# Row statistics three groups sooner, sources three groups ahead, second weights and shift kept from the first stage

### What does this kernel compute?

```python
# x + gnn(layernorm(x)); inside the gnn the rows are normalised again
x_norm = layer_norm(x, norm_g, norm_b)
out1 = gat_conv(x_norm, src, dst, W1, a_src1, a_dst1, b1, H1, C1, N)   # 4 heads of 192
out2 = gat_conv(out1, src, dst, W2, a_src2, a_dst2, b2, H2, C2, N)     # 2 heads of 96
combined = concatenate([x, out2], axis=-1)
return combined @ Wu + bu

# gat_conv: h = x @ W; s_src = (h * a_src).sum(-1); s_dst = (h * a_dst).sum(-1)
# softmax over the edges that reach a node, of leaky_relu(s_src[src] + s_dst[dst]); weighted sum of h[src]
```

### What was edited?

In the first stage the statistics of rows t + 2 are made in slot 5 of tile t (before: rows t + 1 in slot 0 of tile t), with those of rows 1 ahead of the loop. ScalarE takes the roots of t + 2 behind the copies of t + 1, in slot 7 (before: the roots of t + 1 ahead of slot 0's sources), and makes sources three groups ahead instead of two, in the same ring of four buffers. W2 is loaded by SyncE in the first stage, behind Wu, into a tile that both stages hold; the shift -mean * rstd is made by VectorE tile by tile in the first stage, and its whole-tensor operation at the start of attention, with the semaphore that ScalarE waited for, goes.

```diff
--- before.py
+++ after.py
@@ -126,6 +126,7 @@
         bases = sb("bases", [LISTED, LISTED + 1])
         base_i = sb("base_i", [1, LISTED + 1], I32)
         RING = 4
+        SOURCES = 3
         hot_src = [sb(f"hot_src{b}", [P, CHUNK, P], BF16) for b in range(RING)]
         hot_key = [sb(f"hot_key{b}", [P, CHUNK, KEYS], BF16) for b in range(RING)]
         w1 = sb("w1", [P, KD, D])
@@ -141,6 +142,7 @@
         stats = sb("stats", [P, 2, 6])
         mean_var, rstd = keep["mean_var"], keep["rstd"]
         std = sb("std", [P, 2])
+        x_shift, w2 = keep["x_shift"], keep["w2"]
         again = sb("again", [P, T])
         eps_twice = sb("eps_twice", [P, 1])
 
@@ -227,6 +229,7 @@
                     load_x(t)
                 sp.wait_ge(pairs_ready, PER_TILE)
                 sp.dma_start(wu[:, :, :], a["Wu"][0:D, :].rearrange("(k p) n -> p k n", p=P)).then_inc(wu_in, 16)
+                sp.dma_start(w2[:, :, :], a["W2"].rearrange("(k p) n -> p k n", p=P)).then_inc(keep["w2_in"], 16)
                 sp.wait_ge(zeros_made, 1)
                 for i in range(PAIRS):
                     sp.wait_ge(pairs_ready, (i + 2) * PER_TILE)
@@ -296,18 +299,22 @@
                 for g in range(2):
                     sources(hot_src[g], g, sources_ready, g + 1)
                 roots(0)
+                for g in range(2, SOURCES):
+                    sources(hot_src[g], g, sources_ready, g + 1)
                 take_turned(x0_t[0], 1)
                 for t in range(T):
                     for slot in range(PER_TILE):
                         g = t * PER_TILE + slot
-                        if slot == 0 and t + 1 < T:
-                            roots(t + 1)
-                        if g + 2 < GROUPS:
-                            if g >= 2:
-                                act.wait_ge(pairs_ready, g - 1)
-                            sources(hot_src[(g + 2) % RING], g + 2, sources_ready, g + 3)
+                        if t == 0 and slot == 0:
+                            roots(1)
+                        if g + SOURCES < GROUPS:
+                            if g >= RING - SOURCES:
+                                act.wait_ge(pairs_ready, g - (RING - SOURCES) + 1)
+                            sources(hot_src[(g + SOURCES) % RING], g + SOURCES, sources_ready, g + SOURCES + 1)
                         if slot == 7 and t + 1 < T:
                             take_turned(x0_t[(t + 1) % 2], t + 2)
+                            if t + 2 < T:
+                                roots(t + 2)
                 act.wait_ge(pairs_ready, GROUPS)
 
                 wide = act.value_load(base_i[0:1, LISTED:LISTED + 1], min_val=0, max_val=LISTED)
@@ -466,6 +473,8 @@
                     nc.vector.reciprocal(rstd[:, t, :], std[:, :]).then_inc(dve_step, 1)
                     dve.wait_ge(dve_step, step.up())
                     nc.vector.tensor_tensor(again[:, t:t + 1], std[:, 0:1], rstd[:, t, 1:2], ALU.mult)
+                    nc.vector.scalar_tensor_tensor(out=x_shift[:, t:t + 1], in0=mean_var[:, t, 0:1], scalar=-1.0,
+                                                   in1=rstd[:, t, 0:1], op0=ALU.mult, op1=ALU.mult)
                     if t >= 2:
                         dve.wait_ge(turned, t - 1)
                     nc.vector.tensor_scalar(x0[t % 2][:, :], acc[:, t, :], mean_var[:, t, 0:1], rstd[:, t, 0:1],
@@ -497,14 +506,16 @@
                 dve.wait_ge(x_in[0], 16)
                 measure(0)
                 normalise(0)
+                dve.wait_ge(x_in[1], 16)
+                measure(1)
                 dve.wait_ge(ones_set, 1)
                 for t in range(T):
                     more = t + 1 < T
                     for slot in range(PER_TILE):
                         g = t * PER_TILE + slot
-                        if more and slot == 0:
-                            dve.wait_ge(x_in[t + 1], 16)
-                            measure(t + 1)
+                        if slot == 5 and t + 2 < T:
+                            dve.wait_ge(x_in[t + 2], 16)
+                            measure(t + 2)
                         if g + 2 < GROUPS:
                             key_columns(hot_key[(g + 2) % RING], g + 2).then_inc(keys_ready, 1)
                         if t == 0 and slot == 1:
@@ -590,19 +601,19 @@
         shift_rows = [sb(f"shift_rows{b}", [P, 2, NP]) for b in range(2)]
         weights = [sb(f"weights{b}", [P, NP]) for b in range(RING)]
         EARLY_TILES = 7
-        x_mean, x_rstd = keep["mean_var"], keep["rstd"]
+        x_rstd = keep["rstd"]
         acc, wu, wu_in, b1_wide = keep["acc"], keep["wu"], keep["wu_in"], keep["b1_wide"]
-        x_shift = sb("x_shift", [P, T])
+        x_shift = keep["x_shift"]
         x0, spare = (keep["bd"][:, n * D:(n + 1) * D] for n in range(2))
         b1_w2 = sb("b1_w2", [P, N2])
-        w2 = sb("w2", [P, KD, N2])
+        w2 = keep["w2"]
         a_src2 = sb("a_src2", [P, N2])
         a_dst2 = sb("a_dst2", [P, N2])
         out1_t = [spare.rearrange("p (k n) -> p k n", k=KD), sb("out1_t1", [P, KD, P])[:, :, :]]
         dot = sb("dot_b", [P, 2 * H2, C2])
         banks = ctx.enter_context(nc.psum_tensor("banks_a", [P, 8, 512], F32))
 
-        w2_in = sem("w2_in")
+        w2_in = keep["w2_in"]
         a2_in = sem("a2_in")
         pads_set = sem("pads_set")
         h2_set = sem("h2_set")
@@ -614,7 +625,6 @@
         dots_done = sem("dots_done_b")
         bias_ready = sem("bias_ready")
         bias_out = sem("bias_out")
-        shift_found = sem("shift_found")
         x0_ready = sem("x0_ready_a")
         x0_turned = sem("x0_turned_a")
         x0_out = sem("x0_out_a")
@@ -693,7 +703,6 @@
 
             @block.sync
             def _(sp):
-                sp.dma_start(w2[:, :, :], a["W2"].rearrange("(k p) n -> p k n", p=P)).then_inc(w2_in, 16)
                 sp.dma_start(a_src2[:, :], a["a_src2"].partition_broadcast(P)).then_inc(a2_in, 16)
                 sp.dma_start(a_dst2[:, :], a["a_dst2"].partition_broadcast(P)).then_inc(a2_in, 16)
 
@@ -801,7 +810,6 @@
                             raise_e(L, n)
                     divide(L, L.heads - 1)
 
-                act.wait_ge(shift_found, 1)
                 for t in range(EARLY_TILES):
                     normalise(t)
                     take_x0(t)
@@ -1070,8 +1078,6 @@
                             add_upper(extra[n])
                     invert(L, L.heads - 1)
 
-                nc.vector.scalar_tensor_tensor(out=x_shift[:, :], in0=x_mean[:, :, 0], scalar=-1.0, in1=x_rstd[:, :, 0],
-                                               op0=ALU.mult, op1=ALU.mult).then_inc(shift_found, 1)
                 nc.vector.tensor_scalar(one.src_low[:, :], one.s_src[:, :], SLOPE, None, ALU.mult)\
                     .then_inc(one.low_scaled, 1)
                 nc.vector.tensor_scalar(no_edge[:, :, :], counts[:, :, :], 0.0, NEG, ALU.is_equal,
@@ -2236,6 +2242,9 @@
                 held(graph, "rstd", [P, T, 2])
                 held(graph, "b1_wide", [P, KD, P])
                 held(graph, "wu", [P, KD, D])
+                held(graph, "x_shift", [P, T])
+                held(graph, "w2", [P, KD, H2 * C2])
+                keep["w2_in"] = graph.enter_context(nc.semaphore("w2_in"))
                 keep["wu_in"] = graph.enter_context(nc.semaphore("wu_in"))
                 edges_and_projection(nc, a, keep)
                 held(graph, "no_edge", [P, T, NP], BF16)
```

### Where does the old version spend its time?

How to read it: one execution, slowest core, us unless ns; L and a number is a source line. 1 busy time by engine, 2 the same in 40 slices (tenths; PEclk the granted TensorE clock), 3 DMA queues, 4 the chain that set the end, 5 groups by cost and what they waited for, 6 DMA issues and landing times.

```text
span 1472.4 us, 24330 instructions
## 1 busy us (share of the span) xinstructions
PE 1273.4 (86%) x7040; PEld 1125.4 (76%) x7041; DVE 906.9 (62%) x1793; ACT 503.8 (34%) x1009; POOL 565.5 (38%) x474
## 2 busy tenths in 40 slices
PE   5867786889999698989999993897899999999992
PEld 3433344469999587679999993897899999999992
DVE  5887897978885995658765561244355444444434
ACT  5778881157773285331111110011111111111110
POOL 4000000000000000850027765898888870663872
PEclk9999998999999999799999997799899999999997
DMA  5477400111100000783359957676666762653899
GB/s 202 186 292 293 157 1 22 36 36 37 38 1 1 0 38 19 259 301 120 112 176 405 333 179 251 204 228 209 215 213 226 219 222 84 193 193 129 197 240 312
DMA packets 102550, 242.18 MB, mean 164 GB/s; under 512 B 11665, under 2 KB 45339, under 8 KB 101852
## 3 DMA queue, kind: packets, MB, share of 16 engines
q1 hardware_dynamic: 67388, 136.47, 27.7%
q10 hardware_dynamic: 26784, 73.36, 14.1%
q0 software_dynamic: 8320, 31.63, 7.6%
HBM read 155.22 MB, written 86.19 MB: 164 GB/s over the span
## 4 chain that ended last, share of the span: by engine, by line
PE 41%; DMA 6%; POOL 6%; issue 4%; DVE 1%; POOLq 0%; SPq 0%; DVEq 0%; ACT 0%; ACTq 0%
PE banks L1624 23%; PE banks L1643 11%; POOL w_lo L1494 4%; DMA raw<-in_gWu 4%; PE banks L1611 3%; PE banks L1578 2%; POOL w_hi L1478 2%; PE banks L1632 1%; DMA base_dram<-y 1%; DMA raw<-in_gWd 1%; PE banks L1596 1%; DMA w_hi<-y_dram,place_i 1%; DMA y_dram<-y 0%; PE banks L1587 0%; POOL w_hi L1542 0%
## 5 line engine op out<-in xcount | busy, mean ns | idle before, releaser
L1494 POOL TENSOR_TENSOR w_lo<-raw,w_hi 128x768 fp32r<-128x768 f32 x162 | 301.7, 1862 | 173.9 <-PE banks L1624 89.6
L1624 PE MATMUL banks<-w_hi,x_hi 128*128 (+1 forms) x828 | 298.1, 360 | 49.6 <-POOL w_lo L1494 45.0
L1748 ACT CAST x_hi<-banks 128x384 fp32r<-128x384 f32 x140 | 67.2, 480 | 660.5 <-issue 202.3
L1624 PE MATMUL banks<-w_lo,x_hi 128*128 (+1 forms) x828 | 285.3, 345 | 0.0
L1624 PE MATMUL banks<-w_hi,x_lo 128*128 (+1 forms) x828 | 284.9, 344 | 0.0
L1624 PEld LDWEIGHTS banks<-w_hi,x_hi 128*128 128x128 f32 x828 | 160.6, 194 | 51.8 <-issue 50.4
L896 PEld LDWEIGHTS banks_a<-h,weights 128*128 128x128 f32 x1200 | 181.3, 194 | 21.4 <-DVE weights L1043 16.6
L896 PE MATMUL banks_a<-h,weights 128*128 128x194 f32 (+1 forms) x1200 | 184.2, 314 | 15.0 <-DVE weights L1043 14.3
L1624 PEld LDWEIGHTS banks<-w_lo,x_hi 128*128 128x128 f32 x828 | 160.7, 194 | 0.0
L1624 PEld LDWEIGHTS banks<-w_hi,x_lo 128*128 128x128 f32 x828 | 160.2, 193 | 0.1
L1478 POOL TENSOR_SCALAR w_hi<-raw 128x768 fp32r<-128x768 f32 x162 | 146.7, 906 | 3.7 <-DMA raw<-in_sWu 3.7
(11 more groups left out here) (261 smaller groups left out, 2115.1 us busy)
## 6 DMA issues: line engine op xcount, KB each, us to landing
list_dram<-h SPq DMA_DIRECT2D x5, 4656.0 KB, 13.9
x_row<-list_dram ACTq DMA_DIRECT2D x52, 388.0 KB, 3.9
raw<-in_gWg SPq DMA_DIRECT2D x96, 192.0 KB, 2.7
raw<-in_gWu SPq DMA_DIRECT2D x96, 192.0 KB, 3.3
raw<-in_gWd SPq DMA_DIRECT2D x48, 384.0 KB, 3.2
y_dram<-y ACTq DMA_DIRECT2D x48, 384.0 KB, 3.2
y_dram<-h SPq DMA_DIRECT2D x5, 1536.0 KB, 17.2
x_row<-xh_dram ACTq DMA_DIRECT2D x20, 384.0 KB, 3.5
```

The source lines that it names most:

```text
L1494: nc.gpsimd.tensor_tensor(w_lo[:, b, q * D:(q + 1) * D], r, hi.bitcast(F32), ALU.subtract).then_inc(piece_cut, 1)
L1624: last = nc.tensor.matmul(ps[:, 0:I], rows[b][:, k, :], piece(buffer, w, k, which * I, I), start=(k == 0 and m == 0), stop=(k == KD - 1 an ...
L1748: nc.scalar.copy(x_hi[b][:, 3 * part:3 * part + 3, :], ps_x[:, 0:I]).then_inc(x_hi_ready, 1)
```

### What were the times without the change?

| | us |
|---|---|
| time, median of 3 (lowest to highest) | 1470.18 (1469.99 to 1480.69) |
| the profiled execution's own time | 1474.23 |
| its span | 1472.4 |
| TensorE busy | 1273.4 (86%) |
| VectorE busy | 906.9 (62%) |
| ScalarE busy | 503.8 (34%) |
| GpSimd busy | 565.5 (38%) |

### Did it help?

New time over old: 0.9957, so close to no change.

The kernel after takes 1467.98 us (median of 20 runs, 1464.82 to 1471.91), the kernel before 1473.82 us (20 runs, 1469.23 to 1482.12). The ratio is 0.9957, 95% interval 0.9943 to 0.9971: 6.3 us less, between 4.3 and 8.4 (the two medians alone differ by 5.8 us). The profiled execution of the kernel after has a span of 1467.8 us.

What follows compares the result with a forecast made beforehand. The prediction took VectorE to bound each first-stage tile. Its terms, +0.8, -1.2 and -0.3 us in the first stage, -3.6 and -0.1 us in attention, summed to -4.4 us: 1465.8 us, range 1461.5 to 1469.

Steps and rivals of the forecast that it cites:

- TensorE's earlier start in attention: Start of attention: with W2 resident TensorE starts some 4.3 us sooner; stage moves up about 3.6 us, removed shift operation gives 0.1.
- ScalarE's wait for the variances: First stage: 30.6 us in all, removed first by the change, but claimed to hold nothing up.
- VectorE's idle time before the additions: First stage: 28.0 us, read as loading the window's base into a register, longer beside stores; the change leaves it.
- The ten small operations for the shift: First stage, VectorE: 0.17 us alone each, put at half of that in the pipeline, +0.8 us.
- The new order: First stage: statistics move into the first tile's 1.66 us projection wait, -1.2 us; ScalarE's sooner copies start the last tile sooner, -0.3.
- The 0.3 us of the last tile: Last tile of the first stage: ScalarE's copies come sooner, so TensorE starts that tile sooner, -0.3 us.
- The sum of 4.4 us: Whole kernel: all predicted terms of the first stage and attention together, -4.4 us, giving 1465.8 us.
- VectorE's waits for the first upper products: Start of attention: 3.9 us of waiting, claimed to shrink to about one once W2 is resident.
- The strongest way to a slower kernel: First stage: slots 5 and 6 bunch, TensorE starves 1 us in each of 8 tiles, W2 gains nothing; 1478 us; no separate chance.
- The other way: First stage: the 11.0 us put down to products are real waits; time near 1455 us; no separate chance.

### Why was the prediction right, and which of its terms were off?

1. The main cause of the 6.3 us (ratio 0.9957, 0.9943 to 0.9971) is TensorE's earlier start in attention. Before, it waited for W2 until 4.3 us behind the opening of the stage, and VectorE then waited for its first products. With W2 and the shift kept, and nothing else changed, the kernel took 3.8 us less (1.2 to 6.5), and the stretch from the opening to the first shifts fell from 62.7 and 63.8 us (two profiles) to 58.9 us. The prediction put this term at 3.7 us with the shift. W2 is what counts in it: in the kernel before ScalarE's rows with the shift were ready at 226.64 us and waited until 233.34 for TensorE. In the two pairs of profiles this stretch holds two thirds of what the edited code gains (3.3 of 5.0 us and 4.4 of 6.6); the other third, in the first stage, only the profiles show.

2. The prediction said that ScalarE's wait for the variances, 30.6 us, held nothing up. It was so: with the order alone the wait fell to 0.0 us and the time stayed (1.0002, 0.9985 to 1.0019). The wait was turned into another, 26.8 us for a free buffer of source columns; VectorE's queue, which the order leaves as long as it was, sets the pace of both.

3. The prediction read VectorE's idle time before the additions as the load of the window's base, slower beside stores. Two runs show it. With the load moved ahead of the dot products the kernel took 16.0 us less (12.4 to 19.6), and that idle time fell from 28.0 to 7.3 us. With the stores begun two tiles later the long tiles moved by two tiles (18.44 and 18.45 us instead of 20.89 and 20.80), and the wait behind dot products was 0.83 us without stores and 1.49 to 1.51 us beside them. By what path the stores lengthen the load no run shows. The change left that load in its place, so the loop could not shorten by much.

4. Two terms of the first stage were mis-sized, and both made the predicted gain too small. The ten small operations for the shift were put at a cost of 0.8 us; with W2 and the shift alone the first stage grew by 0.17 us. The new order, by itself, was put at 1.5 us less (1.2 in the first tile and 0.3 in the last); the profile shows 2.2 us less (180.53 to 178.28 us from the first projection to the opening). About 1.1 us of that is one measurement: the first tile now makes one more, inside its wait for the projection (1.66 us, then 0.59), and the last tile but one makes one less (18.45 us, then 17.31). About 0.2 us in each of five tiles beside the stores came on top, which I had not foreseen and did not explain. The 0.3 us of the last tile did not come (15.43 us, then 15.39).

5. That the time itself, 1467.98 us, lies so near the 1465.8 predicted is partly luck. The sum of 4.4 us was taken off 1470.18 us, a median of three; over 20 runs the kernel before took 1473.82 us, and from there the same sum gives 1469.4 us, above the range of 1461.5 to 1469. The gain was larger than the sum by 1.9 us, and the two misses offset each other in part.

6. Within attention the gain was 3.3 us in one pair of profiles (62.71 to 59.40 us from the opening to the first shifts) and 4.4 us in the other (63.77 to 59.41), around the 3.7 predicted. VectorE's waits for the first upper products fell from 3.9 to 1.8 us, not to about 1 as predicted, and its wait of 1.11 us for the bias product went. The difference between the pairs lies in TensorE's clock. Its first work in attention, the twelve bias products with W2 and the six transposes behind them, took 3.81 and 0.82 us in one execution of the kernel before, in which the granted clock rose from 0.50 to 1.00 within it (0.68 from 232 to 233.5 us), and 4.21 and 1.49 us in the other, in which it was 0.50 throughout: 1.07 us more, as the stretch is 1.06 us longer. In the kernel after they took 4.18 and 1.49 us both times, in the first profile at 0.50 from 224.06 to 229.52 us, 1.2 of 2.4 GHz, behind 6.49 us in which TensorE had no work; before, it had none for 10.00 us in the one and 10.83 us in the other. The Trainium skill, "TensorE: Matmul & The Clock Gate", section "What's actually happening", says that a gate sets this clock by how busy the engine has been of late; the trace agrees, with the 0.50 behind the 6.49 us.

7. The strongest way to a slower kernel, key columns and statistics bunched in slots 5 and 6 that starve TensorE by 1 us in each tile, did not come: of nine tiles one is longer than before, by 0.2 us (21.00 against 20.80). The other way, that the waits put down to products were real and the time would fall to 1455 us, needed the products to be late; with the order alone 13.8 us are still put down to them, and the load moved alone leaves 1.7 us. In one profile of the kernel after, TensorE's granted clock was 0.83 in two of the tiles beside the stores, against 1.00 before, and they still took 20.7 us, not more than the 20.8 of before.

8. What stays open: behind 290 us the executions of one kernel spread by several us, and TensorE's granted clock differs between them; that the clock is the cause is not shown. At the first shifts the kernel after leads by 4.65 us in the first pair of profiles and by 6.6 us in the second, at the network's start by 0.0 and 6.7 us, at the end by 4.6 and 7.6 us. The lead of the edited code agrees with the 6.3 us of the 20 runs; the network's part in a single pair is not explained.

### What carries over to other kernels?

Ask which engine has no slack before removing another engine's longest wait: here 30.6 us of ScalarE's waiting were worth nothing by themselves, since VectorE's queue was the pace, and most of its idle time (all but 7.3 of 28.0 us) was a register load. Load a register well ahead of the instruction that uses it, with work in between that covers the latency. A load at the head of a stage belongs into the stage before, where the buffer can be held.

### What did the runs show of the hardware?

- VectorE's load of one value from SBUF into a register, behind its dot products and ahead of the addition that uses the value, left 0.83 us of idle time, and 1.49 to 1.51 us while zeros were stored at 304 to 314 GB/s. Moved ahead of the dot products, it took 16.0 us off the kernel.
- The profile put most of the 28.0 us of these waits down to products (11.0 us), to issue (9.0) and to the dot products (6.7); moving the one load left 1.8, 1.7 and 0.2 us under the labels issue, products and dot products. At the same place of a tile the kernel after had another label than the kernel before. So the label did not name the cause.
- The twelve bias products and six transposes at the start of attention took 4.63 us where TensorE's granted clock rose from 0.50 to 1.00 within them, and 5.70 us at 0.50 throughout, in two executions of the same kernel.
- TensorE's granted clock from 500 to 510 us was 1.00 and 0.56 in two executions of the same kernel, and the start of the network lay 5.0 us apart; that the one caused the other is not shown.
